# Node stage of a graph layer: first chunk of x and last store of x1 in two parts, weights folded at the end of the stage, first edge loads ahead of the last stores

## The edit

The chunks of x become a list of pieces: chunk 0 is loaded and normalized as blocks 0 and 1 and then blocks 2 to 6, the others whole. The largest weight (`l2_T`, 96 x 1536 floats) is loaded from SyncE's queue after chunk 6 of x, where it was third in ScalarE's queue at the start. The 24 small matmul passes that fold l2 and l3, and ScalarE's four copies of their result, come after the last block and after the first maps and Silus of the edges. The first index, length and attribute loads of the edges are issued ahead of the store of chunk 12, where they came behind that of chunk 13. Chunk 13 is stored as five blocks and then two. SyncE, in place of GpSimd, waits for the stores and frees the gather buffers. In the epilogue TensorE mixes a block as soon as its transposed copy is ready, and waits for the next block's copy only before it turns that.

```diff
+PIECES = [(0, 0, 2), (0, 2, CH)] + [(ch, 0, CH) for ch in range(1, NCH)]
...
-            def load_x(ch):
-                a, z = ch * CH, (ch + 1) * CH
+            def load_x(i):
+                ch, a, z = PIECES[i]
                 if ch >= XR:
-                    sp.wait_ge(xs_ready, ch - XR + 1)
-                sp.dma_start(xin[:, ch % XR], whole[:, a:z, :]).then_inc(x_loaded[ch], 16)
-
-            def store_x1(ch):
-                a, z = ch * CH, (ch + 1) * CH
-                sp.wait_ge(n_out, z)
-                sp.dma_start(x1.rearrange("(w p) f -> p w f", p=P)[:, a:z, :],
-                             nodes[:, CH * (ch % 2):CH * (ch % 2) + CH, :]).then_inc(x1_stored[ch % 2], 16)
+                    sp.wait_ge(xs_ready, ch - XR + 2)
+                sp.dma_start(xin[:, ch % XR, a:z], whole[:, ch * CH + a:ch * CH + z, :]).then_inc(x_loaded[i], 16)
+
+            def store_x1(ch, a, z):
+                sp.wait_ge(n_out, ch * CH + z)
+                sp.dma_start(x1.rearrange("(w p) f -> p w f", p=P)[:, ch * CH + a:ch * CH + z, :],
+                             nodes[:, CH * (ch % 2) + a:CH * (ch % 2) + z, :]).then_inc(x1_stored[ch % 2], 16)
+
+            def load_len(s, q):
+                sp.dma_start(lens[HALF * s:HALF * s + NBAS, :], len_T[:, bass.ds(q * QT * P, QT * P)]
+                             ).then_inc(len_loaded[s], 16)
+
+            def load_idx(s, q):
+                sp.dma_start(idx[:, s, :], src_q[bass.ds(q, 1)].rearrange("o p j -> p (o j)")
+                             ).then_inc(idx_loaded[s], 16)
+
+            def load_attr(s, q):
+                sp.dma_start(attr[:, s, :, :], attr_q[bass.ds(q, 1)].rearrange("o p j c -> p (o j) c")
+                             ).then_inc(attr_loaded[s], 16)
 
             load_x(0)
+            load_x(1)
             sp.dma_start(nvs[:], nv).then_inc(nv_loaded, 16)
-            load_x(1)
+            load_x(2)
             sp.dma_start(wn[:], wn_in).then_inc(wn_loaded, 16)
+            load_x(3)
             sp.dma_start(dstu[:], dst_u).then_inc(dstu_loaded, 16)
-            load_x(2)
-            load_x(3)
+            load_x(4)
             sp.dma_start(dst_i[:], dst_t).then_inc(dst_loaded, 16)
             for ch in range(XR, NCH + XR):
                 if ch < NCH:
-                    load_x(ch)
-                store_x1(ch - XR)
-
-            def load_len(s, q):
-                sp.dma_start(lens[HALF * s:HALF * s + NBAS, :], len_T[:, bass.ds(q * QT * P, QT * P)]
-                             ).then_inc(len_loaded[s], 16)
-
-            def load_idx(s, q):
-                sp.dma_start(idx[:, s, :], src_q[bass.ds(q, 1)].rearrange("o p j -> p (o j)")
-                             ).then_inc(idx_loaded[s], 16)
-
-            def load_attr(s, q):
-                sp.dma_start(attr[:, s, :, :], attr_q[bass.ds(q, 1)].rearrange("o p j c -> p (o j) c")
-                             ).then_inc(attr_loaded[s], 16)
-
-            sp.wait_ge(zeroed, 1)
-            for s in range(LQ):
-                load_idx(s, s)
-            for s in range(BQ):
-                load_len(s, s)
-                load_attr(s, s)
+                    load_x(ch + 1)
+                if ch == XR + 2:
+                    sp.dma_start(wl2[:], w["l2_T"]).then_inc(w_loaded, 16)
+                if ch == NCH + XR - 2:
+                    sp.wait_ge(zeroed, 1)
+                    for s in range(LQ):
+                        load_idx(s, s)
+                    for s in range(BQ):
+                        load_len(s, s)
+                        load_attr(s, s)
+                if ch < NCH + XR - 1:
+                    store_x1(ch - XR, 0, CH)
+            store_x1(NCH - 1, 0, CH - 2)
+            store_x1(NCH - 1, CH - 2, CH)
+
+            for k in range(2):
+                sp.wait_ge(x1_stored[k], 16 * (NCH // 2 + k))
+            sp.sem_inc(g_free, BP)
             reps = passes(sp)
...
             reps = passes(pool)
-            for k in range(2):
-                pool.wait_ge(x1_stored[k], 16 * (NCH // 2))
-            pool.sem_inc(g_free, BP)
...
-            for to, fr in ((wl3s[:], w["Ws_l3"]), (wl3v[:], w["Wv_l3"]), (wl2[:], w["l2_T"])):
+            for to, fr in ((wl3s[:], w["Ws_l3"]), (wl3v[:], w["Wv_l3"])):
...
+            def root(i):
+                ch, a, z = PIECES[i]
+                act.wait_ge(var_ready, i + 1)
+                nc.scalar.activation(std[:, ch % 2, a:z], var[:, ch % 2, a:z], ACT.Sqrt).then_inc(std_done, 1)
...
             evac_out(NB - 1)
+
+            def silu(s):
+                take(act, pre_ready)
+                nc.scalar.activation(hid[:, s, :], bank_a[s][:], ACT.Silu).then_inc(hid_ready, 1)
+
+            silu(0)
+            act.sem_inc(len_mapped, 1)
+            silu(1)
+            act.sem_inc(len_mapped, 1)
 
             act.wait_ge(fold_mm, 1)
...
-                    op = transposed()
+                    transposed().then_inc(aggT_ready, 1)
                 if k - 2 < NB:
                     evacuate(k % 2)
-                elif k - 3 < NB:
-                    op.then_inc(aggT_ready, 1)
...
+            def norm(i):
+                ch, a, z = PIECES[i]
+                if i + 1 < len(PIECES):
+                    stats(i + 1)
+                center(i)
+                dve.wait_ge(std_done, i + 1)
+                nc.vector.reciprocal(rstd[:, ch % 2, a:z], std[:, ch % 2, a:z])
                 dve.drain()
-                if ch + 1 < NCH:
-                    moments(ch + 1)
-                nc.vector.tensor_tensor(arc[:, ch % 2],
-                                        nvs[:, 0:2, ch * CH:(ch + 1) * CH].unsqueeze(3).to_broadcast([P, 2, CH, 5]),
-                                        rstd[:, ch % 2, :].unsqueeze(1).unsqueeze(3).to_broadcast([P, 2, CH, 5]),
+                if i + 1 < len(PIECES):
+                    moments(i + 1)
+                nc.vector.tensor_tensor(arc[:, ch % 2, :, a:z],
+                                        nvs[:, 0:2, ch * CH + a:ch * CH + z].unsqueeze(3).to_broadcast([P, 2, z - a, 5]),
+                                        rstd[:, ch % 2, a:z].unsqueeze(1).unsqueeze(3).to_broadcast([P, 2, z - a, 5]),
                                         ALU.mult)
                 dve.drain()
-                if ch + 1 < NCH:
-                    variance(ch + 1)
-                scaled(ch)
+                if i + 1 < len(PIECES):
+                    variance(i + 1)
+                scaled(i)
...
-            pe.wait_ge(w_loaded, 16 * N_W)
-            for k in range(2):
-                nc.tensor.matmul(bank_o[:, MID * k:MID * k + S], wl2[:, k, 0, :], wl3s[:], start=True, stop=True,
-                                 skip_group_check=True)
-                for block_, at in enumerate((MID * k + S, 192 + 64 * k, 192 + 64 * k + V, 320 + 64 * k,
-                                             320 + 64 * k + V)):
-                    op = nc.tensor.matmul(bank_o[:, at:at + V], wl2[:, k, 1 + block_, :], wl3v[:], start=True,
-                                          stop=True, skip_group_check=True)
-            op.then_inc(fold_mm, 1)
...
-                if b % CH == 0:
-                    pe.wait_ge(xs_ready, ch + 1)
+                if b % CH == 0 or b == PIECES[1][1]:
+                    pe.wait_ge(xs_ready, ch + (1 if b < PIECES[1][1] else 2))
...
             pe.wait_ge(n_out, NB)
             pe.wait_ge(fc_loaded, 64)
-            pe.wait_ge(fold_done, 1)
             nc.tensor.matmul(bank_c[:, 0, 0:FEAT], zero[:, 0:P], zero[:, 0:FEAT], start=True, stop=True,
                              skip_group_check=True)
             first_map(0)
             first_map(1)
+            pe.wait_ge(w_loaded, 16 * N_W)
+            for k in range(2):
+                nc.tensor.matmul(bank_o[:, MID * k:MID * k + S], wl2[:, k, 0, :], wl3s[:], start=True, stop=True,
+                                 skip_group_check=True)
+                for block_, at in enumerate((MID * k + S, 192 + 64 * k, 192 + 64 * k + V, 320 + 64 * k,
+                                             320 + 64 * k + V)):
+                    op = nc.tensor.matmul(bank_o[:, at:at + V], wl2[:, k, 1 + block_, :], wl3v[:], start=True,
+                                          stop=True, skip_group_check=True)
+            op.then_inc(fold_mm, 1)
             take(pe, hid_ready)
             first_map(0)
             second_map(0, 0, len_free)
@@ -847,6 +862,7 @@
             take(pe, hid_ready)
             take(pe, b_free)
             second_map(1, 0)
+            pe.wait_ge(fold_done, 1)
...
-                take(pe, agg_copied if k - 2 < NB else aggT_ready)
+                take(pe, aggT_ready)
                 mix(sums_done if k == NB else None)
                 if k - 2 < NB:
+                    take(pe, agg_copied)
                     turn()
```

(122 more changed lines are left out.)

## The program it belongs to

```python
h = relu(layernorm(x))                       # 12500 x 160
x1 = linear(h, l1)                           # node table, gathered by the edges
sc = linear(h, sc)
weight = silu(edge_length_embedded @ W_fc1) @ W_fc2        # 200000 x 192
edge_feat = products(weight, x1[edge_src], edge_attr)      # 200000 x 384
agg = segment_sum(edge_feat, edge_dst) / 4
out = C_S * sc + C_X * linear(linear(agg, l2), l3)
return x + out
```

## Where the time went without the edit

| what | before |
|---|---|
| median of 3 runs | 2224.18 us (2223.88 to 2232.04) |
| the profiled execution, its own time | 2225.28 us |
| its span | 2223.5 us |
| mean granted TensorE clock | 0.992 |
| busy: TensorE matmul, ScalarE, VectorE, GpSimd | 96%, 83%, 78%, 72% |
| ScalarE busy from 20 to 113 us | 76.51 of 93 us |
| VectorE busy from 20 to 113 us | 86.23 of 93 us |

### Its profile

The page is one execution under the profiler, slowest core; times in us unless marked ns, Lnnn a source line. Parts: engine busy times, 40 slices in busy tenths (PEclk is TensorE's granted clock), DMA queues, the critical chain, the costliest instruction groups (busy, mean ns, idle before and its releaser), DMA issues. The chain is left out here.

```text
span 2223.5 us, 65237 instructions
## 1 busy us (share of the span) xinstructions
PE 2125.0 (96%) x9843; PEld 1471.1 (66%) x9844; DVE 1740.2 (78%) x5505; ACT 1846.7 (83%) x7079; POOL 1598.4 (72%) x1595
## 2 busy tenths in 40 slices
PE   7979999999999999999999999999999999999998
PEld 7956666666666666666666666666666766666676
DVE  8947777777777777777778877887888888888887
ACT  5868888888888888888888888888888888888886
POOL 0047777777777777777777777777777777777774
PEclk9979999999999999999999999999999999999999
DMA  5523232233333333333333333333333333333333
GB/s 179 157 68 69 68 69 69 68 69 71 71 72 73 71 74 74 74 75 75 77 75 77 78 75 76 80 77 78 80 78 80 79 79 77 81 79 80 81 82 65
DMA packets 252581, 176.76 MB, mean 79 GB/s; under 512 B 147533, under 2 KB 223030, under 8 KB 252558
## 3 DMA queue, kind: packets, MB, share of 16 engines
q0 software_dynamic: 75792, 129.45, 23.8%
q1 hardware_dynamic: 147792, 30.28, 6.9%
q10 hardware_dynamic: 28974, 16.75, 2.6%
HBM read 160.24 MB, written 16.05 MB: 79 GB/s over the span
## 5 line engine op out<-in xcount | busy, mean ns | idle before, releaser
L394 POOL DMA_INDIRECT G<-x_table,idx x1568 | 1588.5, 1013 | 533.9 <-issue 392.0
L464 ACT ACTIVATE work<-bank_b,attr 128x96 f32<-128x96 f32 x6272 | 1511.3, 392 | 322.1 <-ACTq L222 303.3
L900 PE MATMUL bank_c<-work 128*128 128x384 f32 x3136 | 1185.1, 498 | 32.4 <-PEq L222 21.4
L900 PEld LDWEIGHTS bank_c<-work 128*128 128x128 f32 x3136 | 548.7, 190 | 342.6 <-issue 161.2
L829 PEld LDWEIGHTS bank_b<-wfc,hid 128*128 128x128 f32 x3148 | 547.4, 191 | 229.7 <-issue 75.7
L829 PE MATMUL bank_b<-wfc,hid 128*128 128x192 f32 x3148 | 647.3, 329 | 17.3 <-PEq L222 16.8
L729 DVE TENSOR_TENSOR work<-work,G 128x256 f32<-128x256 f32 x1568 | 595.1, 421 | 0.0
L723 DVE TENSOR_TENSOR dot<-G,work 128x192 f32<-128x192 f32 x784 | 280.4, 358 | 373.5 <-DVEq L222 324.9
L714 DVE TENSOR_TENSOR work<-iota_f,rel 128x256 f32<-128x256 f32 x785 | 329.2, 419 | 26.8 <-DVEq L222 24.1
L733 DVE TENSOR_REDUCE work<-dot 128x64 f32<-128x192 f32 x784 | 287.6, 367 | 0.0
L724 DVE TENSOR_TENSOR work<-G,work 128x192 f32<-128x192 f32 x784 | 277.1, 353 | 0.0
(11 more groups left out here) (88 smaller groups left out, 549.1 us busy)
## 6 DMA issues: line engine op xcount, KB each, us to landing
G<-x_table,idx POOLq DMA_INDIRECT x1568
lens<-in_len_T SPq DMA_DIRECT2D x396, 20.0 KB
xin<-in_x SPq DMA_DIRECT2D x14, 560.0 KB, 5.1
x_table<-nodes SPq DMA_DIRECT2D x14, 560.0 KB, 3.3
xw<-in_x ACTq DMA_DIRECT2D x98, 80.0 KB
out<-outs ACTq DMA_DIRECT2D x97, 80.0 KB
idx<-in_src_q SPq DMA_DIRECT2D x396, 2.0 KB
attr<-in_attr_q SPq DMA_DIRECT2D x394, 8.0 KB
```

Of the source, the lines that this page charges most:

```text
L394: pool.indirect_dma_start(out=G[:, n, j, :], out_offset=None, in_=x1, in_offset=bass.IndirectOffsetOnAxis(ap=idx[:, s, h * 2 + j:h * 2 + j ...
L464: op = nc.scalar.activation(wts[:, r, j, c, :], bank_b[h][:, col:col + MID], ACT.Copy, scale=attr[:, s, 2 * h + j, c:c + 1])
L900: op = nc.tensor.matmul(bank_c[:, bass.ds(q, 1), 0:FEAT].rearrange("p o f -> p (o f)"), hot[:, n, j, :], prod[:, n, j].rearrange("p c f -> ...
```

## A guess before measuring

VectorE was taken to set the pace at the start; the 2,075 us of edge bodies keep their work and only start earlier. The terms 3 + 3 + 0.8, about 7 us off 2224.2 us, give 2217 us, range 2211 to 2223 us.

## Timing with the edit

New time over old: 0.9973, so close to no change.

| | before | changed |
|---|---|---|
| median of 22 runs | 2224.03 us (2219.4 to 2232.04) | 2218.86 us (2212.63 to 2223.23) |
| ratio to before, 95% interval | | 0.9973 (0.9964 to 0.9982) |
| span of the profiled execution | 2223.5 us | 2216.9 us |
| mean granted clock | 0.992 | 0.995 |

The ratio says 6.0 us less (4.0 to 8.0 us), 0.27%. The two profiled executions differ by 6.6 us. Where these lie is read from three marks in the timelines.

A forecast was written before the change was run, and what follows sets the result against it.

The forecast's parts named there:

- The start, 3 us forecast: First 17 us: VectorE sets the pace; chunk 1 landing earlier and blocks worked off ahead leave about 3 us.
- 2/7 of 1.31 + 2.55 us leaves the path: Start: blocks 0 and 1, centered and scaled in the wait for chunk 1, take 1.1 us off the path.
- the other step: Start: without the 0.6 MB of l2_T beside it, chunk 1 of x lands 2 us earlier.
- ScalarE is full in the node stage: Node stage: ScalarE, taken to be full from chunk 2 on, keeps the start's gain of about 3 us.
- The handover, 3 us forecast: Node stage to edges: first gather 2 us sooner, second product 4 to 5 us sooner, counted as 3 us.
- the edge bodies need both: Handover: bodies need both first gather and second product, so the gain is counted as 3 us.
- strongest way to a loss: Start of edges and bodies: the fold holds up the start's gain and the rhythm worsens, giving 2229 us.
- hidden at the start: Handover: the fold's 24 passes and four copies, hidden before, now stand between ScalarE's first Silus and first scaling.
- The forecast's other half, a worse rhythm in the bodies: Edge bodies: the earlier start gives gathers and loads a less favourable rhythm, costing 0.03 us in each of 392.
- The epilogue, 0.8 us forecast: Epilogue: the mix's shorter wait for transposed copies saves 0.8 us over two blocks.
- the mix no longer waits for the second copy: Epilogue: the second copy comes 0.4 us after the first; not waiting for it on two blocks saves 0.8 us.

## Looking back

### Why the prediction was right

The forecast was 2217 us (2211 to 2223 us) as the sum of three terms: 3 us at the start, 3 us at the handover from the node stage to the edges, 0.8 us in the epilogue. Measured were 2218.86 us, 6.0 us off (4.0 to 8.0 us), and in the profiled executions 2.7, 4.0 and 0.2 us. The side and the size are right, but that the terms add up so closely (6.8 us forecast, 6.9 us in the profiles) is in part luck: the handover gave 1.0 us more than forecast and start and epilogue 0.9 us less, and within the start two errors cancel.

**Main cause.** The largest part of the gain lies in the handover, and it comes from requesting the first lengths of the edges earlier: at 105.6 us, 10 us before the last block is evacuated, where they were requested 3.0 us after it. Before, TensorE's first map waited 3.62 us for them. With only the first index, length and attribute loads put back behind the last store the kernel took 2227.17 us, a ratio of 1.0012 (1.0002 to 1.0021) to the kernel before: the gain was gone. With only these loads moved in the kernel before it took 2220.05 us, 0.9983 (0.9973 to 0.9994). The handover, from the last evacuation to the third body, was 28.57 us before, 24.55 us with the change, 24.85 us with the loads alone, and 31.94 us with all but the loads.

**The start, 3 us forecast, 2.7 us measured, but for half the reason.** Two causes were named: chunk 1 of x lands 2 us earlier without the 0.6 MB of l2_T beside it, and two blocks worked off ahead take 1.1 us from the path. The first gives everything: with chunk 0 whole and l2_T late the statistics of chunk 2 began at 14.43 us, 2.9 us before the 17.36 us of the kernel before. With chunk 0 in two parts they began at 14.67 us; with two parts and l2_T back at the start, at 17.73 us. So the step that failed is that "2/7 of 1.31 + 2.55 us leaves the path": it left out what the two parts add, a second set of small operations, a wait of 0.81 us for the attributes and one of 0.41 us for wn, the weights of the node stage. It was worth -0.2 us, and the other step 2.9 us and not 2 us; the sum came out near 3 us all the same. l2_T was issued from ScalarE's queue and the x chunks from SyncE's, and l2_T held up SyncE's transfers all the same: with it the attributes landed at 8.9 us, without it at 5.4 us. The Trainium skill states in DMA: Bandwidth & Descriptors, "Issuing engines are not separate DMA queues", that transfers started by ScalarE, SyncE or GpSimd all run on the same 16 DMA engines and interleave. The trace agrees, by the 8.9 and 5.4 us.

**The start's gain is kept.** The last evacuation came 2.72 us earlier (115.34 against 118.06 us), as forecast, and the edge stage passed it on: the lead at the third body, 6.74 us, was 6.39 us at the last one. The reason given, that ScalarE is full in the node stage, does not hold: from 20 to 113 us it was busy for 76.51 of 93 us before, TensorE for 90.64 us.

**The handover, 3 us forecast, 4.0 us measured.** The first gather came 2.3 us sooner after the last block, with 2 forecast. The second product, which makes the edge weights that ScalarE scales, came 6.1 us sooner, with 4 to 5 forecast. I took the smaller of the two shifts with something added, as "the edge bodies need both". This is the step that mis-sized the term, as the gathers had slack: with the loads moved alone the first gather stood where it was while the bodies gained 3.7 us, and with the last chunk of x1 stored whole, and not as five blocks and two, the first gather and the second load of the lengths came 1.25 us later and the third body only 0.6 us.

Two things in the handover were overlooked. Before, TensorE waited 1.89 us ahead of its first maps for the last evacuation and ScalarE's copies of the fold; in the changed kernel it waits 0.52 us, for the evacuation alone. And as the maps wait for nothing now, they run at the full clock: four took 1.13 us, where they took 2.65 us before, when the clock had fallen to half at 121.2 us. With the fold in the handover and the loads late it is worse: TensorE paused for 4.26 us, was granted half the clock, and the fold took 5.3 us where it takes 2.9 us in the changed kernel.

**The fold on the path.** The forecast's strongest way to a loss was that the fold's 24 passes and four copies, "hidden at the start", now stand in the handover. Half of that was misread: the passes were at the start, but the four copies stood in the handover before as well (118.38 to 119.76 us). The fold is on the path in the changed kernel: with the passes put back at the start and the copies ahead of the first Silus the handover fell from 24.55 to 21.93 us, 1.4 of the 2.6 us up to the first scaling. ScalarE's sequencer is let go by the fold at 120.05 us and scales first at 124.72 us; between lie register loads and one jump into the loop, whose branch is at 121.84 us and the next instruction at 124.28 us. But the same part takes l2_T from the start, which is worth 2.9 us there, so it is nearly even: with the fold and l2_T at the start the third body came 0.4 us later. Without the early lengths, the fold moved alone, it is a loss of 4.85 us in the handover against a gain of 2.91 us at the start. The forecast's other half, a worse rhythm in the bodies, did not come: the lead at the last body is within 0.4 us of that at the third.

**The epilogue, 0.8 us forecast, 0.2 us measured.** The step "the mix no longer waits for the second copy" took away a wait that was not the last. Before and after, the mix starts 1.46 and 1.45 us after the first copy began, 0.15 us after VectorE has finished reading the previous mix from bank_o (2208.86 against 2209.01 us in the changed kernel). That reading, which frees the bank, comes last of the waits. The 0.2 us left lie at the last mix, which ran at half clock before (1.83 us) and at full clock in the changed kernel (1.01 us).

### What to carry to other kernels

Where one stage hands over to another, list for each engine what its first instruction needs and request the small inputs before the last transfers of the old stage; here eight small loads moved ahead of two stores were most of the gain, and with them TensorE ran its first products and the fold at the full clock. Before splitting a first transfer, look for what else moves beside it: taking 0.6 MB out of the first microseconds gave the whole gain of the start, and the split nothing on top of it. A wait that is removed is worth something only if it comes last: check in the timeline which of the waits of an instruction ends just ahead of its start.

### What the runs showed of the hardware

In these kernels a jump into a loop that is reached for the first time takes long. On TensorE the jump into the loop of the bodies took 3.00 us before and 3.54 us after, that past the unused branch of the first body 2.20 and 2.26 us, the same in the second body 1.07 and 1.59 us. The three together were between 5.67 and 7.91 us over the eight kernels. In the changed kernel they took 1.1 us more than before, of which nothing was foreseen. None of TensorE's some 1,360 later branches took over 0.24 us. The Trainium skill states in Runtime: NRT & Kernel Launch, "Instruction fetch mechanics", that a taken branch whose target isn't in the window already fetched forces a fetch by DMA before execution can go on. The trace agrees with that as far as it goes: only the first passes are slow. That a fetch lies behind them is not shown by any run here, and why the same jump takes up to 0.6 us longer in one kernel than in another was not tried.

The trace's records of the granted clock show only the two levels, 2.4 and 1.2 GHz. In the handover every kernel had the half clock for a while, and on the whole the long handovers are those with much of it: 27.3 us of half clock where the handover took 33.42 and 31.94 us, 23.9 us before (28.57 us), 13.7 us in the changed kernel (24.55 us), 10.2 us with the fold at the start (21.93 us). Which of the two brings about the other no run separates.

In the node stage the clock fell to 1.2 GHz for 3.4 us in six of the eight profiled executions. In all eight TensorE pauses once around there (the pause ends between 32.1 and 35.4 us), for 1.75 to 3.88 us, while it waits for VectorE's scaling. The length of this pause alone does not say where the clock falls: it fell after 2.36 us in the kernel before and after 3.88 us in the changed one, and it stayed after 3.06 us with the edge loads late and after 1.75 us with chunk 0 whole.

From the third body to the end of the span the eight profiled executions took 2075.0 to 2082.5 us, though the code of the bodies is the same in all; from the first scaling of the last body on it was 19.7 to 20.5 us of that. This scatter of 7.5 us is larger than the effect studied, and 22 runs of the changed kernel alone lie between 2212.63 and 2223.23 us. That is why a gain of 6 us needed 22 runs, and why the marks ahead of the bodies say more here than any single time.
